# Filler products of TensorE only ahead of its first real product

## The edit

The condition under which a group of fillers is planned loses its second half. Groups with k = 0 stay; all groups behind the first `agg` task are left out. The order of the real tasks on every engine is computed before this step and is the same.

```diff
 def keep_warm(orders, done, T):
     out, end, k = [], 0, 0
     for part in orders["pe"]:
         start = done["pe", part] - T["pe", part][0]
         n = int(FILL * (start - end) / (SMALL_PRODUCT if k else IDLE_PRODUCT))
         if not end:
             n = int((start - IDENT_READY) / (2 * IDLE_PRODUCT))
-        if n and (not k or max(done[t] for t, _ in node_taken(k)) + LAT <= end):
+        if n and not k:
             out.append(("fill", k, n))
         out.append(part)
         end, k = done["pe", part], k + (part[0] in ("agg", "turn"))
     orders["pe"] = out
```

## The computation

```python
# layer 0: three steps of
m = einsum('bnd,de->bne', h, weight[i])
aggr = einsum('bst,bsd->btd', adj != 0, m)
h = gru_cell(aggr, h, w_ih, w_hh, b_ih, b_hh)
# layer 1: 8 heads; layers 2 and 3: one head
e = leaky_relu(s1[:, :, None] + s2[:, None, :])      # s1, s2: projections of h = x @ W
e = where(adj, e, -9e15)
out = softmax(e) @ h                                 # elu(out) in layer 2
x = layernorm(x + out)                               # after every layer
```

## Where the time went without the edit

| what | value |
|---|---|
| time, median of 3 runs | 409.87 us (409.76 to 410.54) |
| the profiled execution: its own time | 410.15 us |
| its span, slowest core (of 405.8 to 408.2) | 408.2 us |
| TensorE (PE) busy | 397.9 us (97%), 3625 products |
| ScalarE (ACT) busy | 273.6 us (67%) |
| VectorE (DVE) busy | 267.1 us (65%) |
| GpSimd (POOL) busy | 178.5 us (44%) |
| fillers on the f32 identity (1.5 to 15.3 us) | 20, busy 4.1 us |
| fillers on the bf16 identity (337.7 to 400.3 us) | 373, busy 27.2 us |
| mean granted TensorE clock, by core | 0.994 to 0.998 |

### Its profile

One profiled execution on the slowest core, in us unless ns is written; L12 is line 12 of the kernel. 1 busy time (PEld: TensorE's weight loads), 2 busy tenths in 40 slices (PEclk: granted clock), 3 DMA queues, 4 the chain that ended last, 5 costly groups with the idle time before them and its releaser, 6 DMA issues.

```text
span 408.2 us, 9967 instructions; the slowest of 8 cores (405.8 to 408.2 us)
## 1 busy us (share of the span) xinstructions
PE 397.9 (97%) x3625; PEld 377.9 (93%) x3625; DVE 267.1 (65%) x676; ACT 273.6 (67%) x792; POOL 178.5 (44%) x428
## 2 busy tenths in 40 slices
PE   7999999999999999999999999999999999999993
PEld 6999999999899999999999999999999998889992
DVE  3787353667565883786646766767755788669873
ACT  2443443445897776545689675666677889999883
POOL 3054044144406475465531533554653253526665
PEclk9999999999999999999999999999999999999999
DMA  7981000022000000021000000000000000000002
GB/s 188 270 239 41 0 2 2 0 66 67 4 0 2 2 2 2 26 76 59 0 29 2 2 1 2 2 0 2 28 29 4 0 2 4 2 2 5 1 3 103
DMA packets 13244, 12.92 MB, mean 32 GB/s; under 512 B 7141, under 2 KB 8717, under 8 KB 13197
## 3 DMA queue, kind: packets, MB, share of 16 engines
q1 hardware_dynamic: 13197, 12.29, 10.4%
HBM read 8.53 MB, written 2.10 MB: 26 GB/s over the span
## 4 chain that ended last, share of the span: by engine, by line
PE 89%; DMA 4%; DVE 3%; SPq 3%; issue 1%; POOL 0%; POOLq 0%; DVEq 0%
PE gates_rz L830 11%; PE gates_rz L831 10%; PE gates_rz L832 10%; PE gates_ih L830 5%; PE gates_ih L832 5%; PE gates_ih L831 5%; PE node_bank L888 5%; PE node_bank L906 5%; DMA adj_in<-in_adj 4%; PE att_bank L1050 3%; PE att_bank L830 3%; PE att_bank L1075 3%; PE node_bank L958 3%; PE att_bank L848 3%; PE att_bank L831 2%; PE att_bank L832 2%
## 5 line engine op out<-in xcount | busy, mean ns | idle before, releaser
L750 POOL TENSOR_TENSOR hn<-h_feat,tr 128x256 f32<-128x256 f32 x48 | 36.2, 755 | 95.2 <-ACT tr L1126 95.0
L830 PE MATMUL gates_rz<-u_hi,wc_hi 128*128 128x256 f32 x192 | 57.6, 300 | 0.0
L830 PE MATMUL gates_rz<-h_hi,whh_hi 128*128 128x256 f32 x192 | 57.4, 299 | 0.0
L832 PE MATMUL gates_rz<-u_hi,wc_lo 128*128 128x256 f32 x192 | 53.6, 279 | 0.0
L831 PE MATMUL gates_rz<-h_lo,whh_hi 128*128 128x256 f32 x192 | 53.6, 279 | 0.0
L831 PE MATMUL gates_rz<-u_lo,wc_hi 128*128 128x256 f32 x192 | 53.6, 279 | 0.0
L832 PE MATMUL gates_rz<-h_hi,whh_lo 128*128 128x256 f32 x192 | 53.6, 279 | 0.0
L1155 ACT ACTIVATE prob<-prob,mtop 128x128 f32<-128x128 f32 x128 | 49.6, 397 | 0.9 <-DVE mtop L1371 0.9
L1115 ACT ACTIVATE tr<-gates_rz,half_b 128x256 f32<-128x256 f32 x48 | 22.7, 473 | 38.1 <-PE gates_rz L832 36.2
L1371 DVE TENSOR_REDUCE mtop<-prob 128x4 f32<-128x512 f32 (+2 forms) x50 | 28.2, 574 | 23.8 <-ACT prob L1150 23.5
L830 PEld LDWEIGHTS gates_rz<-h_hi,whh_hi 128*128 128x128 f32 x192 | 36.3, 189 | 1.1 <-issue 0.9
(11 more groups left out here) (242 smaller groups left out, 1315.9 us busy)
## 6 DMA issues: line engine op xcount, KB each, us to landing
h_feat<-in_xT SPq DMA_DIRECT2D x8, 256.0 KB, 5.1
x_in<-in_x SPq DMA_DIRECT2D x8, 256.0 KB, 6.1
out<-result SPq DMA_DIRECT2D x7, 256.0 KB, 2.1
flat_rows<-sel SPq DMA_DIRECT2D x6, 256.0 KB, 5.7
adj_in<-in_adj SPq DMA_DIRECT2D x8, 128.0 KB, 6.5
y<-in_wT SPq DMA_DIRECT2D x2, 256.0 KB, 6.1
xn<-in_wih SPq DMA_DIRECT2D x2, 256.0 KB, 5.8
y<-in_whh SPq DMA_DIRECT2D x2, 256.0 KB, 7.8
```

The costliest lines, as they stand in the source:

```text
L750: pool.tensor_tensor(dd[c][:], h_feat[r][:, c, :], nn[c][:], ALU.subtract).then_inc(d_ready[c], 1)
L830: pe.matmul(o, w_hi, x_hi, start=start, stop=False, skip_group_check=True)
L832: return pe.matmul(o, w_lo, x_hi, start=False, stop=stop, skip_group_check=True)
```

## On the chip

Run time stayed within half a per cent, down by 0.21%.

| | kernel before | with the change |
|---|---|---|
| time, median (22 runs each) | 409.65 us | 408.62 us |
| ratio to before, 95% interval | | 0.9979 (0.9969 to 0.9989) |
| products of TensorE in the profiled execution | 3625 | 3250 |

A forecast was written before the change was run, and what follows sets the result against it. ScalarE was taken to set the pace up to about 377 us, then a chain between engines with none full. Gain of 1 to 2 us, less what others take back: 409.87 - 1.3 = 408.6 us, range 406.5 to 414.0 us.

The forecast's parts named there:

- Fillers cost time only where a real product behind them was ready before they were done: TensorE, 337.7 to 400.3 us: 373 fillers write an unread bank; near 399 us, 11 hold a transpose back 0.4 us.
- Until 377 us ScalarE sets the pace, so taking fillers out there hardly moves the end: Up to about 377 us: ScalarE busy 4.00 of 4 us (357 to 361 us), so removal only gives TensorE idle time.
- 1 to 2 us after 377 us: Of some 14 filler groups after 377 us, four or five cost 0.2 to 0.4 us each on the path.
- The clock falls less likely, because products remain in every stretch and no pause becomes as long as the one at the end: TensorE's clock falling to 1.2 GHz in thinned stretches, real products taking twice as long; less likely; slower by over 0.2%: 0.28.
- 1.3 us of real work remain in such a window of 4 us: TensorE, 357 to 361 us without fillers: 4.00 - 2.71 = 1.29 us of real work; 1.21 us from 397 to 401 us.
- If it falls, the kernel ends at about 415 us: Clock at 1.2 GHz already in the thinned stretches: real products behind take twice as long, end at about 415 us.

## Looking back

### Why the time came out as forecast although its steps did not all hold

The forecast was 408.6 us, from 1.3 us of gain by fillers that no longer stand ahead of real products; measured were 408.62 us and a gain of 1.0 us. That the time is right to the tenth is luck: a gain that was left out of the sum and a loss that was left out of it nearly cancelled.

**Main cause, shown.** In the kernel before, the filler groups ran on past the moment at which the real product behind them was ready, and delayed the chain of attention work by about 3 us between 337 us and the end. The change takes that delay away and with it what kept TensorE's clock up: seven of eight cores of the profiled execution ran at half clock for 3.4 to 10.2 us while they still had real products, and most of the gain went back. The one core without a loss was 2.8 us ahead at 400 us. Over all 22 executions of the changed kernel the core executions at a mean clock of 0.993 or more (17 of 176) have a mean span of 403.6 us, all of them together 405.3 us: by this the lost clock costs a core 1.7 us on average. With every group cut to half its products, the clock stays at 1.00 up to the last products of all eight cores and nearly all of the delay is gone: 407.18 us, ratio 0.9928 (0.9905 to 0.995), against 0.9979 (0.9969 to 0.9989) for the change.

**Step by step.**

- "Fillers cost time only where a real product behind them was ready before they were done": right. At the place that the prediction priced, the last exponential of ScalarE near 399 us, 11 fillers delayed two transposes by 0.36 us; 0.4 us was the forecast, with 0.2 us for the wake-up where 0.23 us were measured. With all groups halved the delay there was gone.
- "Until 377 us ScalarE sets the pace, so taking fillers out there hardly moves the end": wrong, and the step that failed most plainly. On the core with an undisturbed clock 1.9 us of the gain came up to 377 us, the last 0.6 us of it at a copy at 377.55 us that had waited for TensorE. ScalarE was busy 4.00 of 4 us in the one window read, 357 to 361 us, but not in its neighbours: on core 4 it had 7.70 of 8 us in 337 to 345 us, where it waited 0.24 us for transposes that stood behind 11 fillers. With the fillers put back only from 377 us on, a core that kept its clock still had its 1.9 us.
- "1 to 2 us after 377 us": about right, 0.9 us by 400 us on the undisturbed core (2.8 less 1.9 us) and 1.3 us by its last activation at 404.8 us. The whole held-back time was put at 1 to 2 us, with nothing for the fillers before 377 us, and is about 3 us.
- "The clock falls less likely, because products remain in every stretch and no pause becomes as long as the one at the end": wrong. In the changed kernel no wait of TensorE from 337 us to its last products is longer than 1.4 us on core 0, and it lost the clock twice all the same. The row at the end of the trace, 0.70 after the last product, showed that the clock falls in silence; it did not show that it holds in a thin stretch.
- "1.3 us of real work remain in such a window of 4 us": too low. It subtracts the fillers' busy time from a full window, but products overlap: in the kernel before, the 26 real products of that window (357 to 361 us) cover 2.0 us by themselves. This makes the stretches less thin than forecast, and the clock fell in them still.
- "If it falls, the kernel ends at about 415 us": too high. A stretch of 3.4 us at half clock withholds 1.7 us of full-clock work, and cost a core 1.1 to 1.7 us. To lose 6 us the clock would have to be down for at least 12 us; core 0, with 10.2 us, lost 3.9 us.

The Trainium skill, TensorE: Matmul & The Clock Gate, Part 1, says that TensorE's clock is gated to half while the engine has been little busy and released by activity. The traces agree from 337 us on, with two levels only, 1.00 and 0.50 of 2.4 GHz, and the stretch of products at half clock took 6.07 us against 3.21 us. The same page, HAM oscillation, has the rule to leave no long idle gaps of TensorE. In this case that rule alone would not have kept the clock: it was lost with short pauses only, none over 1.4 us on the core that lost most.

What stays open: how dense the work must be for the clock to hold. With 66 fillers put back between 355 and 361 us the loss near 359 us went away and three cores of one execution still lost the clock some ten microseconds later; with half of all fillers in place none lost it there. Nothing here gives the limit.

### What to carry to other kernels

Filler products planned by modelled gaps are themselves work in an ordered queue: look, group by group, at whether the producer of the next real product was done before the last filler, and size them so that they end early. Cutting them to half was worth three times as much as removing them (0.7% against 0.2%), because the clock held. And before calling an engine the pace-setter of a stretch, read its neighbouring windows and its waits: 7.70 of 8 us with one wait on TensorE is not full.

### What the runs showed of the hardware

The loss of clock is per core and differs from execution to execution: in one execution of the same program core 4 lost none while core 0 had half clock for 10.2 us, and the core with the lowest mean clock changed from run to run. In the profiled execution of the change, four of the seven cores that lost it did so once before 365 us and again only at 395 us or later, with few real products left. The slowest of the eight cores was there the one that was hit hardest, so a saving on one core is worth less than it looks unless it holds on all. The losses before 377 us ended without any filler: the clock was back after 3.4 or 6.8 us, on the real products alone.

A third level stands in the traces of the three experiments, though not in those of the kernel before and of the change: on two to four cores the granted clock was 0.81 for 4.1 to 15.1 us, beginning between 21.5 and 24.0 us. Behind it the clock was 1.00 again for over 300 us, with all eight cores at work.
